# Scaling in place in PSUM, adding from there, and high halves of normalised chunks one slot later

## The chip, the cores and the metric

The kernel runs on one core of one Trainium2 chip. The metric is the device time of one execution in microseconds, lower is better. Three timed runs of the kernel before gave 2985.42, 2995.44 and 2998.70 us, a median of 2995.44 us.

## What is computed

Two attention layers, one after the other, on 8 images of 512 channels and 32 x 32 = 1024 positions, all in float32. Layer 0 has 8 heads of 64 channels, layer 1 a single head of 512 channels:

```python
# layer 0
xn  = group_norm(x, norm_w, norm_b)                 # 32 groups, eps 1e-5
qkv = einsum('oc,bchw->bohw', qkv_w, xn) + qkv_b    # split in q, k, v of 8 heads
w   = softmax(einsum('bct,bcs->bts', q * scale, k * scale))
h   = einsum('bts,bcs->bct', w, v)
x   = x + einsum('oc,bchw->bohw', proj_w, h) + proj_b
# layer 1
hn   = group_norm(x, gamma, beta)                   # 32 groups, eps 1e-6
q, k, v = (conv1x1(hn, w, b) for w, b in ...)
attn = softmax(einsum('bci,bcj->bij', q, k) * c ** -0.5)
out  = einsum('bcj,bij->bci', v, attn)
y    = x + conv1x1(out, proj_w, proj_b)
```

## The kernel before

Every matrix product runs in float16 on pairs: each float32 operand is kept as a high half (the value rounded to float16) and a low half (the rest), and a product is the three terms high x high, high x low and low x high, added in PSUM. So each operand made on the way (normalised input, q, k, v, probabilities, attention) costs a step that writes the high half and one that subtracts it and writes the low half. GpSimd (POOL) makes nearly all the low halves; ScalarE (ACT) makes the high halves of probabilities and stages, VectorE (DVE) those of the normalised input.

The work is laid out by hand in 8 batches of 72 slots. Each slot has one softmax unit of 128 query rows x 1024 keys: 64 slots belong to layer 0 of batch b, 8 slots (`L1_AT`, line 66: 28, 31, 36, 39, 44, 47, 52, 57) to layer 1 of batch b - 1. A unit goes through scores (PE, in three pairs of PSUM banks in turn), `row_max` and `row_bias` (DVE), `exponentials` (ACT), `split_hi` (ACT, a slot later), `split_lo` (POOL, two slots later), a DMA transpose (three slots later) and the second product: `pv0` for layer 0, five slots after every fourth unit, `nm1` and `pv1` for layer 1, six slots later.

Between the units PE computes other pieces, in the slots that the tables name: `qkv` fills, the projection of layer 0 (`PROJ_AT`, line 74: slots 70, 71, 0, 1 and 6, 7, 8, 9), `g` (`G_AT`, line 75: slots 18, 19, 19, 20 and 20 to 23) and `u` (slots 26 to 33) for layer 1, and small `gn` sums for the norms. All pieces take turns on two PSUM banks (`bank`), so a piece waits in `bank_free` (line 736) until the piece two before it has been read out: for a staged one when ACT has copied it (`staged`), for the others when DVE has (`evacuated`).

- `stage` (line 923, ACT): copies a `qkv`, `g`, `u` or `proj` piece from its bank, scaled and with its bias, to one of two staging buffers `stg`, and writes the high half of all but `proj`.
- `residual0` (line 1056, DVE, a slot later, at the end of the slot): adds the staged projection to x1 and takes the statistics for the norm of layer 1.
- `y_of_pv1` (line 1020, DVE): scales each of the four 128-column parts of a layer 1 output by the inverse row sums (`nrm`) into SBUF and adds it to x1 with the bias; `store_y` then writes it out.
- `norm_variances` (line 1095, DVE): small steps on 16 columns.
- The normalised input z: ACT `normalise` writes chunks of 128 x 512 to two buffers `zst` (`Z1_AT`, line 81: two chunks in each of slots 15 to 18; `Z0_AT`, line 86: one in each of 54 to 57, two in 60 and 61), DVE `z_his` (line 1077) the high half and POOL `z_los` (line 1190) the low half in the same slot. `normalise` waits for the low half of the chunk two before.

Each engine runs its own list in program order, slot after slot. On DVE a slot is: row maximum and bias, norm steps, inverse sums, the evacuations of pv0, nm1 and pv1, then `z_his`, then `residual0` of the slot before. On POOL: `split_lo`, the low half of the attention, `lo_of_stage` (line 1163), then `z_los`. On ACT: `split_hi` of the slot before, the exponential, `normalise`, `stage`.

Of the kernel before, what the change touches and what calls it, by code (L numbers as in the profile page):

```python
# [34 lines left out]
ALU = mybir.AluOpType  # L35
# [142 lines left out]
STAGE_NO = numbers("qkv", "proj", "g", "u")  # L178
STAGED = list(STAGE_NO)
SPLIT_NO = numbers("qkv", "g", "u")  # L180
# [4 lines left out]
PV1_BEFORE = {piece: sum(PIECE_NO[other] < i for other in PV1_NO) for piece, i in PIECE_NO.items()}  # L185
# [54 lines left out]
def build(nc, x, w, y, consts, scratch, scratch_b, scratch_wide):  # L240
    ctx = ExitStack()
    with ctx:
# [22 lines left out]
        pvsbuf = sb("pv_staging", 5 * P)  # L265
# [24 lines left out]
        pvs0 = pvsbuf[:, 0:4 * P].rearrange("p (k t) -> p k t", k=2)  # L290
        pvs1 = pvsbuf[:, 4 * P:5 * P]
# [284 lines left out]
        stg_hi, split_done, resid_done = sem("stg_hi"), sem("split_done"), sem("resid_done")  # L576
        nrm_copied, att_lo = sem("nrm_copied"), sem("att_lo")
        y_scaled, y_ready = sem("y_scaled"), sem("y_ready")
# [45 lines left out]
        with nc.Block() as block:  # L624

            @block.sync
            def _(sp):
# [42 lines left out]
                def store_y(b, u):  # L670
                    sp.wait_ge(y_ready, PV1_NO[("pv1", b, u)] + 1)
                    cols = slice((u - 1) * P, (u + 1) * P)
                    sp.dma_start(of_batch(y, b)[:, :, cols], x1[:, :, cols]).then_inc(y_stored[u // CT], DMA_INC)
# [52 lines left out]
            def _(pe):  # L726
# [22 lines left out]
                def scores0(k, b, p, tile):  # L749

                    nat = qk_nats[p % 2]
                    if tile == 0:
                        pe.wait_ge(split_done, SPLIT_NO[("qkv", b, p, 3)] + 1)
# [12 lines left out]
                def scores1(k, b, u):  # L766
                    pe.wait_ge(split_done, SPLIT_NO[("g", b, u // (TT // 2), CT - 1)] + 1)
# [16 lines left out]
                def pv0_piece(piece):  # L784
# [6 lines left out]
                    if q % QUARTERS == 0:  # L791
                        pe.wait_ge(split_done, SPLIT_NO[("qkv", b, p, 5)] + 1)
# [24 lines left out]
                def pv1_piece(piece):  # L817
                    _, b, u = piece
                    k = unit_no(1, b, u)
                    if u == 0:  # L820
                        pe.wait_ge(split_done, SPLIT_NO[("u", b, TT - 1)] + 1)
# [83 lines left out]
            def _(act):  # L905
# [17 lines left out]
                def stage(piece):  # L923
                    m = STAGE_NO[piece]
                    act.wait_ge(piece_done, PIECE_NO[piece] + 1)
                    if m >= 2:
                        before = STAGED[m - 2]
                        if before in SPLIT_NO:
                            act.wait_ge(split_done, SPLIT_NO[before] + 1)
                        else:  # L930
                            act.wait_ge(resid_done, RESID_NO[before] + 1)
                    scale, bias = QSC, None
# [3 lines left out]
                    if piece[0] == "proj":  # L936
                        scale, bias = out_scale[:, 0:1], b_out0[:, piece[3]:piece[3] + 1]
                    if piece[0] == "g":
                        bias = b_g[:, piece[3]:piece[3] + 1]
                    if bias is None:  # L940
                        nc.scalar.activation(stg[:, m % 2, :], bank(piece), ACT.Copy, scale=scale).then_inc(staged, 1)
# [319 lines left out]
```

## Time and profile before

| | |
|---|---|
| median of three runs | 2995.44 us (2985.42 to 2998.70) |
| the profiled execution | 2995.82 us, of which the span from first to last instruction is 2994.0 us |
| mean granted clock of TensorE | 0.956 of full |
| busy: PE, DVE, ACT, POOL | 89%, 49%, 61%, 62% of the span |
| HBM | 44 GB/s over the span |

The page gives totals of the whole span. The table by stretches and the timeline show where in it an engine idles; times in them are in us from the span's start. A number in square brackets at the end of a timeline row is how long the engine idled before that instruction, and who released it. L1033 is line 1033 of the kernel before.

### The profile page before, as it was taken

The numbers are of one execution on the slowest core, as the hardware profiler recorded it, in microseconds if no ns is written. First come the engines' busy times: TensorE is split into PE (matmuls) and PEld (weight loads), VectorE is DVE, ScalarE is ACT, GpSimd is POOL, SyncE is SP. The second block draws the span as 40 slices with busy tenths as digits, with TensorE's granted clock in tenths as the row PEclk, the third lists the DMA queues.
The fourth block names the chain that finished last, engine by engine and source line by source line (L and its number), as shares of the span: only waits on it lengthen the run. The fifth ranks groups of instructions, "written<-read, shape, count | busy, mean of one in ns | idle before, by whom it ended". The sixth has DMA issues, their size and how long they took to land.

```text
span 2994.0 us, 61652 instructions
## 1 busy us (share of the span) xinstructions
PE 2664.2 (89%) x25344; PEld 1679.4 (56%) x25344; DVE 1465.0 (49%) x2960; ACT 1822.2 (61%) x2576; POOL 1869.8 (62%) x1300
## 2 busy tenths in 40 slices
PE   8478699997999999998999989998999989999698
PEld 6345454665556655565546655566556655466346
DVE  4255464445634555355644456355643556345413
ACT  1286677556764667556775567655785567756331
POOL 0276778556775668656784668746785567755331
PEclk7588899999999999999999999999999999999899
DMA  5189897678876887778877688767977788668513
GB/s 188 60 152 197 149 183 152 135 138 181 152 151 140 164 160 151 152 143 164 166 144 152 141 169 149 152 141 153 177 154 141 140 176 153 134 119 149 111 29 71
DMA packets 1332376, 436.50 MB, mean 146 GB/s; under 512 B 1252608, under 2 KB 1301888, under 8 KB 1328640
## 3 DMA queue, kind: packets, MB, share of 16 engines
q1 hardware_dynamic: 1332096, 432.56, 72.7%
q8 instruction: 201, 3.29, 0.4%
q14 instruction: 79, 0.65, 0.1%
HBM read 107.40 MB, written 23.07 MB: 44 GB/s over the span
## 4 chain that ended last, share of the span: by engine, by line
PE 64%; DVE 11%; ACT 7%; issue 6%; POOL 6%; DMA 4%; POOLq 0%; ACTq 0%; DVEq 0%; SPq 0%
PE work L732 34%; PE work L806 11%; PE scores L732 10%; PE scores L759 7%; DVE small L982 4%; POOL probs_hl L1160 3%; DMA probs_t<-probs_hl 3%; ACT probs L911 3%; PE work L781 3%; DVE x_z L1081 2%; ACT z_staging L959 1%; ACT staging L943 1%; ACT probs_hl L921 1%; POOL att_u L1165 1%; DVE z L1081 1%
## 5 line engine op out<-in xcount | busy, mean ns | idle before, releaser
L1160 POOL TENSOR_TENSOR probs_hl<-probs,probs_hl 128x1024 f16<-128x1024 f32 x576 | 1230.5, 2144 | 148.2 <-ACT probs_hl L921 146.1
L911 ACT ACTIVATE probs<-scores,small 128x1024 f32<-128x1024 f32 x576 | 688.5, 1195 | 692.2 <-DVE small L987 689.6
L982 DVE TENSOR_REDUCE small<-scores 128x1 f32<-128x1024 f32 x576 | 701.2, 1217 | 669.9 <-PE scores L759 342.6
L921 ACT ACTIVATE probs_hl<-probs 128x1024 f16<-128x1024 f32 x576 | 603.4, 1048 | 36.5 <-DMA probs_t<-probs_hl 30.2
L759 PE MATMUL scores<-nat 64*128 64x512 f16 x3072 | 387.0, 386 | 99.2 <-ACT probs L911 96.4
L1171 POOL TENSOR_TENSOR att_u<-pv_staging,att_u 128x256 f16<-128x256 f32 (+1 forms) x171 | 99.2, 591 | 576.1 <-DVE pv_staging L1013 576.1
L732 PE MATMUL work<-probs_t,att_u 128*128 128x128 f16 x6144 | 373.2, 225 | 58.1 <-ACT staging L943 35.0
L806 PE MATMUL work<-probs_t,nat 128*64 128x256 f16 x6144 | 379.7, 283 | 47.7 <-DMA probs_t<-probs_hl 47.5
L732 PEld LDWEIGHTS work<-probs_t,att_u 128*128 128x128 f16 x6144 | 366.3, 101 | 62.7 <-ACT staging L943 38.2
L806 PEld LDWEIGHTS work<-probs_t,nat 128*64 128x64 f16 x6144 | 356.5, 115 | 52.9 <-issue 51.0
L732 PE MATMUL work<-z,wqkv_pair 128*128 128x512 f16 x1536 | 355.0, 383 | 20.2 <-issue 9.9
L732 PE MATMUL scores<-x_z,xin_g 128*128 128x512 f16 x1536 | 342.1, 379 | 0.0
L1165 POOL TENSOR_TENSOR nat<-staging,nat 128x512 f16<-128x512 f32 x192 | 226.0, 1177 | 176.7 <-ACT nat L947 176.1
L759 PEld LDWEIGHTS scores<-nat 64*128 64x128 f16 x3072 | 131.7, 95 | 318.3 <-ACT probs L911 104.2
L732 PEld LDWEIGHTS work<-z,wqkv_pair 128*128 128x128 f16 x1536 | 143.6, 98 | 208.6 <-issue 47.9
L732 PEld LDWEIGHTS scores<-x_z,xin_g 128*128 128x128 f16 x1536 | 147.9, 98 | 176.0 <-issue 4.4
L732 PE MATMUL work<-x_z,wide 128*128 128x512 f16 x768 | 173.0, 383 | 36.1 <-ACT staging L943 20.9
L1028 DVE SCALAR_TENSOR_TENSOR pv_staging<-work,small,norm_staging 128x128 f32<-128x128 f32 x128 | 44.4, 347 | 293.0 <-PE work L732 293.0
L732 PE MATMUL work<-wqkv_pair,z 128*128 128x128 f16 x3072 | 181.2, 219 | 0.0
L732 PEld LDWEIGHTS work<-wqkv_pair,z 128*128 128x128 f16 x3072 | 173.0, 98 | 10.0 <-issue 10.0
L732 PE MATMUL work<-wide,x_z 128*128 128x512 f16 x768 | 174.0, 382 | 4.8 <-DMA wide<-w_wide 4.8
L732 PE MATMUL work<-att_u,wide 128*128 128x512 f16 x768 | 172.8, 382 | 2.9 <-POOL att_u L1171 2.9
(111 smaller groups left out, 2454.5 us busy)
## 6 DMA issues: line engine op xcount, KB each, us to landing
wide<-w_wide SPq DMA_DIRECT2D x24, 1024.0 KB, 5.9
xin_g<-x SPq DMA_DIRECT2D x16, 1024.0 KB, 6.6
wqkv_pair<-w_pairs SPq DMA_DIRECT2D x32, 512.0 KB, 4.9
x_z<-x SPq DMA_DIRECT2D x16, 1024.0 KB, 6.3
y<-x_z SPq DMA_DIRECT2D x32, 512.0 KB, 3.7
z_staging<-x SPq DMA_DIRECT2D x56, 256.0 KB, 3.7
probs_t<-probs_hl SPq DMA_TRANSPOSE x576, 4.5
wqkv_pair<-w_pairs SPq DMA_DIRECT2D x32, 256.0 KB, 3.9
```

Source lines behind the costliest of these rows:

```text
L732: mm = nc.tensor.matmul(out, lhs(a), rhs(c), start=(i + k == 0), stop=(i == len(terms) - 1 and k == 2))
L759: mm = nc.tensor.matmul(scores[:, (k + head) % BANKS0, half, :], nat[rows, 0, a, tile * P:tile * P + P], nat[rows, 1, c, cols_of(half)], s ...
L781: return nc.tensor.matmul(out, row_inv[:, col:col + 1].broadcast_to([P, rows]), ident, start=True, stop=True)
L806: mm = nc.tensor.matmul(out[rows, 0:2 * P], v_cur[:, a, kt, rows], probs_t0[:, lowest:lowest + step + 1:step, head, c, kt, :], start=(kt + ...
L911: nc.scalar.activation(probs32[k % P32_SLOTS], scores[:, k % BANKS0, :, :].rearrange("p a t -> p (a t)"), ACT.Exp, bias=exp_bias[:, k % BA ...
L921: nc.scalar.activation(probs_hi[k % BOTH_SLOTS], probs32[k % P32_SLOTS], ACT.Copy).then_inc(hi_done, 1)
L982: v.tensor_reduce(neg_max[:, k % BANKS0:k % BANKS0 + 1], scores[:, k % BANKS0, :, :], AX.XY, ALU.max, negate=True).then_inc(neg_max_done, 1)
L1028: return v.scalar_tensor_tensor(homes[o % 2], bank(piece)[:, o * P:o * P + P], out_scale[:, 1:2], nrm[:, 0:P], ALU.mult, ALU.mult)
L1081: v.tensor_copy((z0, z1)[layer][:, 0, i % CT, cols_of(i // CT)], zst[:, n % 2, :]).then_inc(z_hi, 1)
L1160: g.tensor_tensor(probs_lo[k % BOTH_SLOTS], probs32[k % P32_SLOTS], probs_hi[k % BOTH_SLOTS], ALU.subtract).then_inc(lo_done, 1)
L1165: g.tensor_tensor(split_home(piece, 1), stg[:, STAGE_NO[piece] % 2, :], split_home(piece, 0), ALU.subtract).then_inc(split_done, 1)
L1171: last = g.tensor_tensor(lo, pvs0[:, PV0_NO[piece] % 2, cols], hi, ALU.subtract)
```

## The change

1. Projection pieces of layer 0 aren't staged any more. ACT scales them in place in their PSUM bank (`scale_proj`), and `residual0` adds x1 to the bank's contents. The bank is free when DVE has added (`resid_done`), not when ACT has copied. `residual0` moves from the end of DVE's slot to right behind `row_bias`.
2. `y_of_pv1` scales the four parts in place in PSUM, all four first, and then adds them to x1 from there. The bank is free after the eighth instruction instead of the sixth. The buffer `pvs1` and the semaphore `y_ready` go.
3. `norm_variances` keeps deviations and squares in the PSUM bank of the `gn` piece, with one more small instruction, and frees the bank at its end.
4. `z_his` and `z_los` run a slot later: `z_his` behind `row_bias` of the next slot, `z_los` behind `split_lo` and the attention's low half of the next slot, and `lo_of_stage` goes to the end of POOL's slot, behind `z_los`.

```diff
@@ bank_free (PE)
                         if before in STAGE_NO:
                             pe.wait_ge(staged, STAGE_NO[before] + 1)
+                        elif before in RESID_NO:
+                            pe.wait_ge(resid_done, RESID_NO[before] + 1)
                         else:
                             pe.wait_ge(evacuated, EVAC_NO[before] + 1)
@@ ACT
+                def scale_proj(piece):
+
+                    act.wait_ge(piece_done, PIECE_NO[piece] + 1)
+                    nc.scalar.activation(bank(piece), bank(piece), ACT.Identity, scale=out_scale[:, 0:1],
+                                         bias=b_out0[:, piece[3]:piece[3] + 1]).then_inc(proj_scaled, 1)
@@ y_of_pv1 (DVE), the new form
+                    for o in range(CT):
+                        v.scalar_tensor_tensor(part(o), part(o), out_scale[:, 1:2], nrm[:, 0:P], ALU.mult, ALU.mult)\
+                         .then_inc(y_scaled, 1)
+                    for o in range(CT):
                         xs = x1[:, o, u * P:u * P + P]
...
+                        dve.wait_ge(y_scaled, CT * n + o + 1)
+                        last = v.scalar_tensor_tensor(xs, part(o), b_out1[:, o:o + 1], xs, ALU.add, ALU.add)
+                    last.then_inc(evacuated, 1)
@@ residual0 (DVE)
-                    src = stg_of(piece)
+                    xs = x1[:, o, cols_of(half)]
                     dve.wait_ge(resid_loaded[half], (b + 1) * DMA_INC)
-                    v.tensor_tensor(x1[:, o, cols_of(half)], src, x1[:, o, cols_of(half)], ALU.add).then_inc(resid_done, 1)
+                    dve.wait_ge(proj_scaled, RESID_NO[piece] + 1)
+                    v.tensor_tensor(xs, bank(piece), xs, ALU.add).then_inc(resid_done, 1)
@@ norm_variances (DVE)
-                    v.tensor_scalar(neg_mean, bank(piece)[:, 0:CT], -0.25, None, ALU.mult).then_inc(evacuated, 1)
+                    v.tensor_scalar(neg_mean, bank(piece)[:, 0:CT], -0.25, None, ALU.mult)
+                    v.scalar_tensor_tensor(mean_dist, means, -0.25, part_mean, ALU.mult, ALU.add).then_inc(gn_chain, 1)
+                    gn_step(k, 2, v.scalar_tensor_tensor(dist, means, -0.25, part_mean, ALU.mult, ALU.add))
+                    gn_step(k, 3, v.tensor_tensor(squares, dist, mean_dist, ALU.mult))
+                    v.scalar_tensor_tensor(mean_dist, squares, T / 4.0, part_sq, ALU.mult, ALU.add).then_inc(evacuated, 1)
@@ DVE, order in a slot
                         row_bias(UNIT_NO[(b, s)], unit_at(b, s)[0])
+                    for piece in PIECES_AT.get(earlier(b, s, 1), ()):
+                        if piece in RESID_NO:
+                            residual0(piece)
+                    if has_l1(b):
+                        z_his(1, b - 1, Z1_AT.get(s - 1, ()))
+                    if has_next(b):
+                        z_his(0, b + 1, Z0_AT.get(s - 1, ()))
...
-                    if has_l1(b):
-                        z_his(1, b - 1, Z1_AT.get(s, ()))
-                    if has_next(b):
-                        z_his(0, b + 1, Z0_AT.get(s, ()))
-                    for piece in PIECES_AT.get(earlier(b, s, 1), ()):
-                        if piece in RESID_NO:
-                            residual0(piece)
@@ POOL, order in a slot
-                    for piece in PIECES_AT.get(earlier(b, s, 1), ()):
-                        if piece in SPLIT_NO:
-                            lo_of_stage(piece)
...
-                        z_los(1, b - 1, Z1_AT.get(s, ()))
+                        z_los(1, b - 1, Z1_AT.get(s - 1, ()))
...
-                        z_los(0, b + 1, Z0_AT.get(s, ()))
+                        z_los(0, b + 1, Z0_AT.get(s - 1, ()))
+                    for piece in PIECES_AT.get(earlier(b, s, 1), ()):
+                        if piece in STAGE_NO:
+                            lo_of_stage(piece)
```

## Rows read from the trace of the kernel before

**Rows 1.** The page, part 1: busy time of each engine.

```profile
PE 2664.2 (89%) x25344; PEld 1679.4 (56%) x25344; DVE 1465.0 (49%) x2960; ACT 1822.2 (61%) x2576; POOL 1869.8 (62%) x1300
```

**Rows 2.** Stretches: length; busy PE, PEld, DVE, ACT, POOL; clock; DMA share; GB/s.

```profile
444.00:785.00 341.00, 313.76 (x3111) 197.75 (x3111) 175.50 (x359) 221.67 (x315) 229.85 (x161) 0.98 0.78 153
...
444.00:455.00 11.00, 10.31 (x114) 6.58 (x114) 6.39 (x17) 7.04 (x11) 6.10 (x6) 1.00 0.75 184
455.00:490.00 35.00, 28.47 (x290) 17.56 (x288) 20.40 (x34) 29.25 (x43) 33.91 (x30) 1.00 0.70 130
...
670.00:706.00 36.00, 25.46 (x253) 15.40 (x250) 22.93 (x43) 25.99 (x37) 28.11 (x19) 0.97 0.78 169
720.00:745.00 25.00, 20.05 (x180) 10.52 (x180) 14.66 (x25) 20.87 (x29) 20.34 (x13) 1.00 1.06 228
```

**Rows 3.** Timeline of PE, slots 56 to 63: start, duration, what, idle before.

```profile
677.93 1.47 PE L759 MATMUL scores<-nat 64*128 64x512 f16 x12 [1.48 <-ACT probs L911]
...
679.65 5.52 PE L732 MATMUL work<-probs_t,att_u 128*128 128x128 f16 x96
...
694.90 1.47 PE L759 MATMUL scores<-nat 64*128 64x512 f16 x12 [2.42 <-ACT probs L911]
...
705.93 7.93 PE L732 MATMUL work<-probs_t,att_u 128*128 128x128 f16 x96 [6.64 <-ACT staging L943]
```

**Rows 4.** Timeline of ACT and DVE, slots 56 to 62.

```profile
676.58 1.20 ACT L911 ACTIVATE probs<-scores,small 128x1024 f32<-128x1024 f32 x1 [0.93 <-DVE small L987]
...
678.48 1.05 ACT L921 ACTIVATE probs_hl<-probs 128x1024 f16<-128x1024 f32 x1
...
698.95 1.20 ACT L911 ACTIVATE probs<-scores,small 128x1024 f32<-128x1024 f32 x1 [0.52 <-DVE small L987]
...
704.00 1.20 ACT L911 ACTIVATE probs<-scores,small 128x1024 f32<-128x1024 f32 x1 [1.39 <-DVE small L987]
...
678.61 0.43 DVE L1081 CAST z<-z_staging 128x512 f16<-128x512 f32 x1 [2.00 <-ACT z_staging L959]
678.96 1.22 DVE L982 TENSOR_REDUCE small<-scores 128x1 f32<-128x1024 f32 x1
680.21 0.21 DVE L987 TENSOR_SCALAR small<-small 128x1 f32<-128x1 f32 x1
```

**Rows 5.** Timeline of DVE at slot 58, an addition of `y_of_pv1`.

```profile
686.32 2.22 DVE L1033 SCALAR_TENSOR_TENSOR x_z<-norm_staging,small,x_z 128x128 f32<-128x128 f32 x1
```

**Rows 6.** Tile views: count, duration in ns min/median/max, first and last start.

```profile
L1028 DVE SCALAR_TENSOR_TENSOR pv_staging<-work,small,norm_staging x128: 335/350/353, 568.4 to 2989.5; 128x128 f32<-128x128 f32 x128
L1033 DVE SCALAR_TENSOR_TENSOR x_z<-norm_staging,small,x_z x128: 334/346/2217, 569.2 to 2990.3; 128x128 f32<-128x128 f32 x128
L1060 DVE TENSOR_TENSOR x_z<-staging,x_z x64: 680/1064/1902, 393.5 to 2829.3; 128x512 f32<-128x512 f32 x64
L1081 DVE CAST z<-z_staging x64: 414/427/2372, 120.9 to 2425.0; 128x512 f16<-128x512 f32 x64
```

**Rows 7.** Timeline of POOL and PE, slots 16 to 19.

```profile
466.35 2.13 POOL L1160 TENSOR_TENSOR probs_hl<-probs,probs_hl 128x1024 f16<-128x1024 f32 x1
...
469.25 2.45 POOL L1196 TENSOR_TENSOR x_z<-z_staging,x_z 128x512 f16<-128x512 f32 x2
...
466.91 2.75 PE L732 MATMUL work<-z,wqkv_pair 128*128 128x512 f16 x12 [0.98 <-DVE pv_staging L1013]
...
471.80 5.34 PE L732 MATMUL work<-x_z,wide 128*128 128x512 f16 x24 [0.74 <-issue]
...
480.12 2.76 PE L732 MATMUL work<-x_z,wide 128*128 128x512 f16 x12 [2.98 <-ACT staging L943]
```

**Rows 8.** Timeline at slots 9 and 10: staging, the two fills, the residual.

```profile
437.71 0.77 ACT L943 ACTIVATE staging<-work,small 128x512 f32<-128x512 f32 x1
...
438.79 5.35 PE L732 MATMUL work<-z,wqkv_pair 128*128 128x512 f16 x24
...
440.28 1.90 DVE L1060 TENSOR_TENSOR x_z<-staging,x_z 128x512 f32<-128x512 f32 x1
```

More of the change, by code:

```diff
@@ L184 @@
 PV1_NO = numbers("pv1")
-PV1_BEFORE = {piece: sum(PIECE_NO[other] < i for other in PV1_NO) for piece, i in PIECE_NO.items()}
 UNIT_SLOT = {}
@@ L670, in store_y @@
                 def store_y(b, u):
-                    sp.wait_ge(y_ready, PV1_NO[("pv1", b, u)] + 1)
+                    sp.wait_ge(evacuated, EVAC_NO[("pv1", b, u)] + 1)
                     cols = slice((u - 1) * P, (u + 1) * P)
@@ L926, in stage @@
                     if m >= 2:
[L927 to L932, printed above, removed]
+                        act.wait_ge(split_done, m - 1)
+                    bias = None
                     if piece[0] == "qkv" and piece[3] < 4:
@@ L973, in _ @@
                             stage(piece)
+                        if piece in RESID_NO:
+                            scale_proj(piece)
             @block.vector
@@ L998, in nrm_free @@
                         dve.wait_ge(evacuated, EVAC_NO[piece])
-                    if PV1_BEFORE[piece] > 0:
-                        dve.wait_ge(y_ready, PV1_BEFORE[piece])
                 def att_of_pv0(piece):
@@ L1045, in y_of_pv1, with part @@
-                    dve.wait_ge(y_scaled, 5 * n + 4)
-                    scaled(3).then_inc(evacuated, 1)
-                    dve.wait_ge(y_scaled, 5 * n + 5)
-                    added(2)
-                    dve.wait_ge(evacuated, EVAC_NO[piece] + 1)
-                    added(3).then_inc(y_ready, 1)
-                def stg_of(piece):
-                    dve.wait_ge(staged, STAGE_NO[piece] + 1)
-                    return stg[:, STAGE_NO[piece] % 2, :]
+                    def part(o):
+                        return bank(piece)[:, o * P:o * P + P]
@@ L1097, in norm_variances @@
                     dve.wait_ge(piece_done, PIECE_NO[piece] + 1)
-                    v.tensor_scalar(neg_mean, bank(piece)[:, 0:CT], -0.25, None, ALU.mult).then_inc(evacuated, 1)
+                    sums, dist, squares = (bank(piece)[:, 16 * i:16 * i + 16].rearrange("p (c s) -> p c s", c=CT)
+                                           for i in range(3))
+                    means = sums[:, 0].rearrange("p (c s) -> p c s", s=1).broadcast_to([P, CT, 4])
+                    v.tensor_scalar(neg_mean, bank(piece)[:, 0:CT], -0.25, None, ALU.mult)
[3 more added lines that the diff above has]
+                    v.scalar_tensor_tensor(mean_dist, squares, T / 4.0, part_sq, ALU.mult, ALU.add).then_inc(evacuated, 1)
                     dve.wait_ge(evacuated, EVAC_NO[piece] + 1)
-                    gn_step(k, 1, v.tensor_tensor(mean_dist, part_mean, neg_mean.rearrange("p (c s) -> p c s", s=1)
-                                                  .broadcast_to([P, CT, 4]), ALU.add))
-                    gn_step(k, 2, v.tensor_tensor(mean_dist, mean_dist, mean_dist, ALU.mult))
-                    gn_step(k, 3, v.scalar_tensor_tensor(mean_dist, mean_dist, T / 4.0, part_sq, ALU.mult, ALU.add))
                     v.tensor_reduce(spread, mean_dist, AX.X, ALU.add).then_inc(gn_in, 1)
```

52 lines of the change are left out of this document (16 added, 36 removed).

## The prediction, made before the changed kernel was run

> **What bounds the kernel.** I read the page's busy line first: TensorE (PE) is busy 89% of the span, no other engine over 62% [rows 1]. So what counts is where PE still idles. The second view is the table by stretches, cut at the places where the PE timeline has gaps. The kernel repeats itself: eight batches of 72 slots, about 341 us each in the table, and six of them hold all the work (layer 0 of a batch, layer 1 of the batch before, the normalisation of the next one). Such a period has 341.00 us with PE busy 313.76, so 27.2 us idle [rows 2]. Its parts: 0.69 us in 444:455 and 6.53 us in 455:490 (35.00 less 28.47), 10.54 us in 670:706 (36.00 less 25.46), 4.95 us in 720:745 [rows 2]; shorter gaps make the other 4.5. Elsewhere PE never stops, and an edit there moves nothing unless it makes PE wait. The third view is the timeline of the two worst stretches, to see who is late.
>
> *Stretch 670:706 (slots 54 to 63; z0, the normalised input of the next batch, is made).* PE waits three times: 1.48 us for an exponential (slot 56), 2.42 us for another (slot 60), 6.64 us for the staging of slot 62, which frees the work bank that the layer 1 product of slot 63 writes [rows 3]. ACT is late because of a loop through VectorE (DVE): exponential at 676.58, normalised chunk, DVE cast of its high half at 678.61, only then the row maximum of the next slot at 678.96, bias, next exponential. ACT has nothing to do for 0.93 us in each turn [rows 4]. The loop is in the program order of DVE: `z_his` of slot s stands before `row_max` of slot s+1, and waits for ACT. Second, at slot 58 an addition of the layer 1 output takes 2.22 us [rows 5], against a median of 0.35 [rows 6], while POOL runs a low-half subtraction; this happens once in each of the six full periods. The tile view tells who suffers: the scaling (L1028, PSUM and SBUF in) lies within 335 to 353 ns over 128 instructions, the addition (L1033, both inputs in SBUF) goes from 334 to 2217, the residual (L1060, both in SBUF) from 680 to 1902, the cast (L1081, SBUF to SBUF) from 414 to 2372 [rows 6]. Only DVE instructions that read two SBUF tensors, or copy SBUF to SBUF, are held up beside POOL.
>
> *Stretch 444:490 (slots 11 to 20; z1, the normalised layer 1 input, is made).* Here POOL is busy 33.91 of 35.00 us [rows 2]: the low halves of the probabilities, of the stages and of z follow each other without a gap, a split of 2.13 us and a pair of z low halves of 2.45 [rows 7]. PE waits for the stages, 0.74 us and 2.98 us among them [rows 7].
>
> **The change part by part.**
>
> *Additions from PSUM (L1060, L1033, the variance steps).* The instruction counts stay but for one more small one per norm, which costs about 0.2 us (the bias, as small, takes 0.21 [rows 4]), 16 times, with PE busy on a second product beside it: nothing. What goes is the hold-up: each of these reads at most one tensor from SBUF afterwards. At slot 58 that is 2.22 - 0.35 = 1.9 us of DVE time on the chain [rows 5, 6]. At slot 10 the residual took 1.90 instead of 0.68, 1.2 us ahead of the next row maximum [rows 6, 8]; PE sees 0.69 us of it, the idle of 444:455 [rows 2]. Writing into PSUM is in no row of before, for DVE or ACT. Nearest: L1028 reads PSUM at a median of 350 ns, L1033 reads SBUF at 346, so the memory makes 4 ns [rows 6]; ACT's staging from PSUM takes 0.77 us [rows 8]. I take the same durations; bounds are 0.1 us either way per instruction, 0.4 us on a layer 1 output, which matters at slot 58 alone: 6 x 0.4 = 2.4 us.
> A page speaks against the additions from PSUM. The Trainium skill (VectorE: DVE Perf Modes, the TRN2 errata) gives a PSUM source 120 fixed cycles against 58 from SBUF at 0.96 GHz, 65 ns more per instruction. By that the four additions of slot 58 take 0.26 us longer and the total would lose 1.6 us in six periods. The medians of L1028 and L1033 above don't show the difference [rows 6], so I leave it out of the sum.
>
> *Banks held longer.* A projection bank is freed by `residual0` (DVE, slot s+1, after that slot's row maximum) and no longer by ACT's staging in slot s. The tightest case is slot 9: staging starts at 437.71 and takes 0.77, row maximum and bias end near 440.3, the addition without hold-up ends at 440.28 + 0.68 = 440.96, and the second of the two fill pieces that start at 438.79 (5.35 for both, so 441.47) needs the bank [rows 8]. 0.5 us to spare: cost nothing, and if the cover goes, a few tenths at each of the 2 or 3 tight places, up to 1.5 us in a period. DVE now waits for ACT's scaling ahead of `invert_sums`, the pv0 evacuation and the next row maximum; in these slots PE is the late one, so nobody waits. The layer 1 bank is freed after eight instructions instead of six, 0.5 us later, with at least one piece of 2.7 us (half of 5.35 [rows 8]) in between: nothing.
>
> *z high halves a slot later.* On DVE the order becomes row maximum of s+1, bias, then the casts of slot s. The row maximum no longer waits for ACT, so ACT's 0.93 us in each turn of the z0 loop can go: exponential to end of the split is 678.48 + 1.05 - 676.58 = 2.95 us against 3.88 with the 0.93 of idle [rows 4]. POOL sets a floor: a split of 2.13 and a z low half of 1.22 (half a pair [rows 7]) make 3.35 a slot, so 0.5 of each turn remains. On PE: the exponential of slot 56 comes one turn's 0.93 earlier and the wait of 1.48 falls to 0.5 (gain 0.9). The wait of 2.42 for slot 60's exponential loses the 1.9 us of slot 58. Before the staging of slot 62 ACT idled 0.52 and 1.39 us for row maxima behind casts [rows 4]; the next normalised chunks now wait for low halves that come a slot later, so I take 1.4 of the 1.9. Sum 4.2 us. A cast of z0 is held up now and then (the range of L1081, rows 6), so I take 4.0 a period, six periods: 24 us. The batch before the first full period has the loop too, without layer 1: 4 turns of 0.5, 2 us.
> In the z1 stretch the same move costs. POOL now does the pair of z low halves after the split of the slot following it. POOL has no gap to lose, so its total stays, but chunk 3 is ready one split later, 473.8 for 471.7, and the first g piece, which starts at 471.80 and waits for just that [rows 7], starts 2.1 us later. Of this the 0.98 us that the piece at 466.91 waited [rows 7] comes back, since the pv0 of slot 16 is evacuated ahead of a row maximum instead of behind it and the piece after it no longer waits. The later stages come about 1.2 us later: net 1.2 lost less 0.7 won at slot 10, 0.5 us in seven periods: 3.5 us back. `lo_of_stage` moves behind the z low halves on POOL; only slots 16 to 19 have both, and it is in that count. No DMA is moved: SP's stores wait for `evacuated` in place of `y_ready`, raised at the same instruction.
>
> *Unchanged:* the 4.95 in 720:745 (splits and transposes after slot 63).
>
> **Sum.** 24 + 2 - 3.5 = 22.5 us. The profiled execution took 2995.8 us (span 2994.0), the median of the three timed is 2995.4. 2995.8 - 22.5 = 2973 us, 0.75% under the median.
>
> **The rivals.**
> A, *more*: after the 6.64 us of idle the granted clock is halved and the layer 1 product of slot 63 takes 7.93 us; the same 96 matmuls took 5.52 at slot 58 [rows 3]. If the shorter gap keeps the full clock (2.4 GHz), 2.41 x 6 = 14.5 us more go, and with z1 neutral 3.5: 2955. For: a wait of 2.98 us in z1 left the clock at 1.00 [rows 2, 7]. Against: I leave a gap of 5 us.
> B, *no change*: ACT is paced by POOL's low halves, not by the row maximum; then the turn of 3.88 stays and only slot 58 gives 6 x 1.9 = 11 us, while z1 loses a whole split less the 0.7 at slot 10, 1.4 x 7 = 10. 2995. If the additions were held up beside POOL all the same, it is this case or worse. For: POOL's 97% in z1. Against: in 670:706 POOL is busy 28 of 36 us [rows 2].
> C, *slower*: POOL stands at the z low halves, in program order, until DVE has done the casts, and these now come behind a row maximum that needs scores PE hasn't yet made. It decides where ACT's normalised chunk is ready before PE's scores. In z1, where POOL sets the pace, each of four slots then loses a row maximum with bias, 1.43 us (1.22 and 0.21 [rows 4]), and one cast held up, some 0.6: 8.1 a period, 57 in seven. 2995.8 - 26 + 57 = 3027. The projection banks would add to it. Against: in z1 the scores of a slot pair are ready ahead of need, as PE itself is the one that waits.
> The Trainium skill (SBUF — State Buffer, Who interferes with whom) says that a cast in the 2-port mode and a GpSimd instruction lock each other out for a whole instruction and that the first to issue wins; a moved cast that falls behind a split would then wait up to a split. In z1 the trace agrees: casts there show it at nearly every slot, and case C holds it.
>
> **How the numbers follow.** Forecast 0.48 (2962 to 2984), A 0.18 (2944 to 2962), B 0.22 (2982 to 3008), C 0.12 (3009 to 3035). The predicted time is the likeliest case's, 2973. From A's lower end to B's upper end leaves out C and a little: 2944 to 3008. What a measurement here can tell from no change is 0.5%, 15 us: faster means under 2980.5, nearly all of the first two cases, 0.65; same 0.23; slower, over 3010.4, 0.12.
>
> **What would show it.** L1060's and L1033's successors without a long tail (maximum within 0.1 us of the median); no 2.2 us instruction at slot 58. ACT's idle of 0.93 in slots 55 to 58 gone. PE idle in the z0 stretch 6.5 us or so for 10.5, the longest gap about 5 us. In z1 the first g piece waits about 3 us, for POOL's z low half. PE still without gaps around the projection pieces; a wait there for `residual0` would be the bank. It is wrong if POOL shows idle ahead of the z low halves (C), if ACT waits at the normalised chunks for POOL (B), or if the clock stays full after the gap (A).

## The result, and the profile after

The changed kernel takes 2950.50 us (median of four, 2947.12 to 2957.58) against 2994.78 of the kernel before (four, 2985.42 to 2998.70): a ratio of 0.985, 95% interval 0.9815 to 0.9886. That is 44 us, 1.5%, and twice the 22.5 us forecast; the time lies inside the range given. The same kernel timed again on another chip gave 0.9838 (0.9817 to 0.9859).

The profiled execution took 2957.58 us, its span is 2955.8 with a mean granted clock of 0.952 (0.956 before). The page's first part, engine by engine:

```profile
PE 2670.0 (90%) x25344; PEld 1678.9 (57%) x25344; DVE 1435.6 (49%) x2976; ACT 1818.0 (62%) x2576; POOL 1861.4 (63%) x1300
```

Against [rows 1] DVE is busy for 29.4 us less and ACT and POOL hardly change; what counts is PE's idle time. It was 2994.0 - 2664.2 = 329.8 us and is 2955.8 - 2670.0 = 285.8: 44.0 us less. PE's busy time grew by 5.8 us with the same 25344 instructions, so part of what the waits gave went into slower matmuls. The span fell by 38.2.

Where: both kernels cut at the starts of the same PE instructions, from slot 12 of batch 1 to slot 12 of batch 2, then its parts: slots 12 to 15, 16 to 25, 26 to 53, 54 to 59, 60 to 63, 64 to the end. The stretches of the kernel before (columns as in [rows 2]):

```profile
444.07:789.09 345.02, 317.78 (x3129) 199.42 (x3129) 179.41 (x364) 225.13 (x320) 232.49 (x162) 0.99 0.79 154
444.07:458.46 14.39, 12.18 (x145) 8.38 (x145) 8.20 (x22) 10.47 (x16) 9.49 (x8) 1.00 0.74 172
458.46:512.26 53.80, 48.78 (x408) 26.73 (x409) 26.60 (x44) 43.11 (x64) 49.45 (x41) 1.00 0.80 150
...
663.70:688.31 24.61, 23.13 (x308) 17.63 (x306) 15.29 (x33) 15.36 (x21) 16.83 (x11) 1.00 0.82 179
688.31:713.79 25.48, 16.42 (x149) 11.34 (x148) 12.74 (x26) 16.55 (x23) 18.08 (x13) 0.87 0.81 145
```

And of the kernel after:

```profile
438.46:776.44 337.98, 318.00 (x3130) 198.02 (x3130) 174.66 (x365) 224.40 (x321) 231.36 (x162) 0.98 0.80 157
438.46:452.09 13.63, 12.11 (x146) 8.34 (x146) 7.71 (x20) 10.17 (x16) 9.50 (x8) 1.00 0.72 171
452.09:507.18 55.09, 51.11 (x408) 27.45 (x409) 27.01 (x44) 43.12 (x64) 49.47 (x41) 0.94 0.75 145
...
657.37:680.94 23.57, 23.13 (x308) 17.63 (x306) 16.85 (x38) 15.04 (x21) 16.95 (x11) 1.00 0.94 198
680.94:701.32 20.38, 15.65 (x150) 10.57 (x148) 12.46 (x21) 16.33 (x23) 18.66 (x13) 0.92 0.94 169
```

Slots 12 to 15 lost their 0.69 us (14.39 to 13.63). Slots 54 to 63 fell from 24.61 + 25.48 to 23.57 + 20.38, 6.1 us less. The z1 stretch, 16 to 25, grew from 53.80 to 55.09 although PE's idle in it fell from 5.02 to 3.98: its matmuls took 2.33 us longer, at a mean clock of 0.94 in place of 1.00. With the same cuts in all batches, worked out from the starts of the PE rows, the six full periods (slots 0 to 71 of batches 1 to 6) changed like this (forecast beside it, us):

| slots | forecast | after | 
|---|---|---|
| 12 to 15 | -4.2 | -4.5 |
| 16 to 25 (z1) | +7.2 | +5.4 |
| 54 to 63 (z0) | -24 | -33.7 |
| all others | 0 | +3.0 |
| batch 0 | -2 | -6.4 |
| batches 7 and 8 | +0.5 | -2.5 |

PE's timeline in the z0 stretch, to be held against [rows 3]:

```profile
670.56 1.47 PE L758 MATMUL scores<-nat 64*128 64x512 f16 x12 [0.44 <-ACT probs L910]
...
672.28 5.52 PE L729 MATMUL work<-probs_t,att_u 128*128 128x128 f16 x96
...
685.33 1.47 PE L758 MATMUL scores<-nat 64*128 64x512 f16 x12 [0.22 <-ACT probs L910]
...
694.22 7.16 PE L729 MATMUL work<-probs_t,att_u 128*128 128x128 f16 x96 [4.51 <-ACT staging L936]
```

The three waits (for the exponentials of slots 56 and 60, and for the staging of slot 62) were 1.48, 2.42 and 6.64 us and are 0.44, 0.22 and 4.51: 5.37 us less in this batch. In batches 2, 3 and 6 of the kernel before the longest was only 5.0 us; the matmuls ahead of it ran slower there, and the stretch from the scores to the product is 11.02 us in all six. So PE's idle in slots 54 to 63 fell by 27.0 us in six periods, and the other 6.7 of the 33.7 are shorter busy time. Behind the longest wait the 96 matmuls still take 7.16 us where they take 5.52 at slot 58. ACT and DVE in the same slots, against [rows 4, 5]. ACT first:

```profile
669.23 1.19 ACT L910 ACTIVATE probs<-scores,small 128x1024 f32<-128x1024 f32 x1
...
672.06 1.19 ACT L910 ACTIVATE probs<-scores,small 128x1024 f32<-128x1024 f32 x1
```

DVE, timeline of slot 58:

```profile
672.62 1.21 DVE L982 TENSOR_REDUCE small<-scores 128x1 f32<-128x1024 f32 x1
673.86 0.21 DVE L987 TENSOR_SCALAR small<-small 128x1 f32<-128x1 f32 x1
674.08 0.89 DVE L1062 CAST z<-z_staging 128x512 f16<-128x512 f32 x1
...
677.84 1.14 DVE L1028 SCALAR_TENSOR_TENSOR work<-work,small,norm_staging 128x128 f32<-128x128 f32 x4 [2.61 <-PE work L729]
678.89 1.12 DVE L1033 SCALAR_TENSOR_TENSOR x_z<-work,small,x_z 128x128 f32<-128x128 f32 x4
679.92 1.22 DVE L982 TENSOR_REDUCE small<-scores 128x1 f32<-128x1024 f32 x1
```

Exponentials follow each other in 2.83 us (672.06 - 669.23) with no idle in between, where a turn took 3.88. The cast stands behind the row maximum. The eight instructions of the layer 1 output take 2.08 us to the next row maximum. The tile views, with the lines that answer to [rows 6]:

```profile
L1028 DVE SCALAR_TENSOR_TENSOR work<-work,small,norm_staging x256: 347/351/361, 562.0 to 2951.0; 128x128 f32<-128x128 f32 x128
L1033 DVE SCALAR_TENSOR_TENSOR x_z<-work,small,x_z x256: 339/341/344, 563.1 to 2952.0; 128x128 f32<-128x128 f32 x128
L1041 DVE TENSOR_TENSOR x_z<-work,x_z x64: 679/692/693, 387.7 to 2789.1; 128x512 f32<-128x512 f32 x64
L1062 DVE CAST z<-z_staging x64: 412/899/2345, 121.1 to 2391.1; 128x512 f16<-128x512 f32 x64
```

Scaling in place costs 351 ns, the addition from PSUM never more than 344 (2217 before), the residual never more than 693 (1902 before). The casts of z0, which still go from SBUF to SBUF, are held up more than before: a median of 899 ns for 427. 42 of the 64 run beside one of POOL's splits, where 1 did, but the next row maximum no longer waits for ACT's chunk through them. The Trainium skill (VectorE: DVE Perf Modes, the TRN2 errata) has 120 fixed cycles for a PSUM source and 58 for SBUF; an estimate from that is 65 ns more for each instruction. The medians disagree: 341 ns from PSUM and SBUF against 346 from SBUF twice.

PE's timeline in the z1 stretch, against [rows 7]:

```profile
462.07 1.47 PE L758 MATMUL scores<-nat 64*128 64x512 f16 x12
467.52 10.66 PE L729 MATMUL work<-x_z,wide 128*128 128x512 f16 x36 [3.98 <-POOL x_z L1180]
478.12 1.47 PE L758 MATMUL scores<-nat 64*128 64x512 f16 x12
```

The first g piece waits 3.98 us for POOL's low half, as forecast in kind (about 3), and the waits of 0.98 and 2.98 us are gone. But 36 matmuls take 10.66 us, where 24 took 5.34 [rows 7], that is 8.0 for 36: 2.6 us went to the clock, whose granted level is 0.50 from 467.52 to 473.00, that is 1.2 GHz.

### The profile page after: what moved, and what is told of

Same layout as the page of the kernel before. It is cut to its first block, busy times and chain, and to the rows that moved or that the text cites. A ratio compares the mean times of both kernels' runs of the same rounds, so it can differ in the third digit from the quotient of the medians.

```text
span 2955.8 us, 61604 instructions
## 1 busy us (share of the span) xinstructions
PE 2670.0 (90%) x25344; PEld 1678.9 (57%) x25344; DVE 1435.6 (49%) x2976; ACT 1818.0 (62%) x2576; POOL 1861.4 (63%) x1300
## 4 chain that ended last, share of the span: by engine, by line
PE 68%; POOL 11%; ACT 5%; DVE 5%; issue 4%; DMA 3%; POOLq 0%; ACTq 0%; DVEq 0%; SPq 0%
PE work L729 37%; PE work L805 11%; PE scores L729 10%; PE scores L758 8%; POOL probs_hl L1144 6%; DMA probs_t<-probs_hl 3%; PE work L780 3%; ACT probs L910 2%; DVE small L982 2%; POOL x_z L1180 1%; POOL nat L1149 1%; ACT probs_hl L920 1%; ACT staging L936 1%; POOL att_u L1149 1%; POOL att_u L1155 1%
## 5 line engine op out<-in xcount | busy, mean ns | idle before, releaser
L920 ACT ACTIVATE probs_hl<-probs 128x1024 f16<-128x1024 f32 x576 | 603.3, 1047 | 36.1 <-DMA probs_t<-probs_hl 30.1
L1155 POOL TENSOR_TENSOR att_u<-pv_staging,att_u 128x256 f16<-128x256 f32 (+1 forms) x171 | 91.9, 548 | 559.2 <-DVE pv_staging L1011 559.1
L729 PE MATMUL work<-z,wqkv_pair 128*128 128x512 f16 x1536 | 354.3, 383 | 12.8 <-issue 9.9
L729 PEld LDWEIGHTS work<-z,wqkv_pair 128*128 128x128 f16 x1536 | 143.6, 98 | 198.5 <-issue 40.4
L729 PE MATMUL work<-x_z,wide 128*128 128x512 f16 x768 | 187.8, 407 | 39.1 <-POOL x_z L1180 28.5
L1028 DVE SCALAR_TENSOR_TENSOR work<-work,small,norm_staging 128x128 f32<-128x128 f32 x256 | 72.6, 352 | 295.2 <-PE work L729 295.2
```

The source lines that it names most:

```text
L729: mm = nc.tensor.matmul(out, lhs(a), rhs(c), start=(i + k == 0), stop=(i == len(terms) - 1 and k == 2))
L920: nc.scalar.activation(probs_hi[k % BOTH_SLOTS], probs32[k % P32_SLOTS], ACT.Copy).then_inc(hi_done, 1)
L1028: v.scalar_tensor_tensor(part(o), part(o), out_scale[:, 1:2], nrm[:, 0:P], ALU.mult, ALU.mult)\
L1155: last = g.tensor_tensor(lo, pvs0[:, PV0_NO[piece] % 2, cols], hi, ALU.subtract)
```

## The experiments

The runs went to three chips, each with its own runs of the kernel before (medians 2999.24, 2998.93 and 3000.95 us); so kernels are compared by their ratios to it. The changed kernel again, as the base for the others: 2951.26 us, 0.9838 (0.9817 to 0.9859).

> The changed kernel unaltered, as the measure for the three beside it on this chip. Its ratio to the kernel before should be 0.985 again, within 0.002; the six full periods win between slots 54 and 64 what they won before, 5.6 us each, and the rest moves by a few us with where the granted clock is halved.

**Parts 1 to 3 alone** (PSUM; both z steps in their old slots and places). Edit: the diff shown above without the last two hunks but for the residual's place.

> The changed kernel with the z high and low halves back in their own slot (and the stages' low halves ahead of them on GpSimd): scaling in place and adding from PSUM alone. Theory T (both parts matter, the order of the casts more): the 0.76 us at slots 12 to 16 stays won in seven periods (5) and the 1.9 us of the long addition at slot 58 in six (11), so about 2978 us; the idle of ScalarE of 0.93 us in front of the exponentials of slots 55 to 58 is back. Rival R (the gain between slots 60 and 64, 4.5 us a period, is all hold-up of two-input additions): 5 + 27, about 2962 us.

Measured: 2980.03 us, 0.9933 (0.9908 to 0.9957), the theory's 2978. PE's timeline, the same three waits:

```profile
671.22 1.47 PE L758 MATMUL scores<-nat 64*128 64x512 f16 x12 [1.48 <-ACT probs L910]
...
685.99 1.47 PE L758 MATMUL scores<-nat 64*128 64x512 f16 x12 [0.22 <-ACT probs L910]
...
697.01 7.80 PE L729 MATMUL work<-probs_t,att_u 128*128 128x128 f16 x96 [6.63 <-ACT staging L936]
```

The PSUM parts shorten the wait for slot 60's exponential (2.42 to 0.22) and nothing of the other two. Slots 12 to 15 are 4.5 us shorter in six periods here, as in the changed kernel, and unchanged with the order alone and with the layer 1 output alone (the next two runs). So that gain comes from parts 1 and 3; the forecast puts it down to the residual, and no run tells the two apart.

**The order alone** (part 4 on the kernel before).

```diff
@@ DVE, behind row_bias
+                        z_his(1, b - 1, Z1_AT.get(s - 1, ()))
+                    if has_next(b):
+                        z_his(0, b + 1, Z0_AT.get(s - 1, ()))
...
-                        z_his(1, b - 1, Z1_AT.get(s, ()))
-                    if has_next(b):
-                        z_his(0, b + 1, Z0_AT.get(s, ()))
@@ POOL, lo_of_stage ahead of the z low halves goes
-                        z_los(1, b - 1, Z1_AT.get(s, ()))
+                        z_los(1, b - 1, Z1_AT.get(s - 1, ()))
...
-                        z_los(0, b + 1, Z0_AT.get(s, ()))
+                        z_los(0, b + 1, Z0_AT.get(s - 1, ()))
+                    for piece in PIECES_AT.get(earlier(b, s, 1), ()):
+                        if piece in SPLIT_NO:
+                            lo_of_stage(piece)
```

> The kernel before with the order of the z halves alone changed (high halves behind the next slot's row maximum, low halves a slot later, the stages' low halves last). T: wins 1.04 us at slots 54 to 58 and about 2.6 of the 4.5 at 60 to 64 in six periods (22), some 6 in the first batch, and gives 0.9 back in the z1 stretch seven times (6): about 2973 us; an addition of 2.2 us at slot 58 is still there or has moved. R: only the 1.04 and the first batch, less the 6: about 2989 us.

Measured: 2968.27 us, 0.9888 (0.9865 to 0.9911), for the theory's 2973. The same waits:

```profile
673.83 1.47 PE L759 MATMUL scores<-nat 64*128 64x512 f16 x12 [0.44 <-ACT probs L911]
...
691.12 2.73 PE L759 MATMUL scores<-nat 64*128 64x512 f16 x12 [2.74 <-ACT probs L911]
...
700.01 7.16 PE L732 MATMUL work<-probs_t,att_u 128*128 128x128 f16 x96 [2.87 <-ACT staging L943]
```

The first wait is the order's alone (0.44), the second isn't shortened by it (2.74 for 2.42). The stretch from the scores that wait for slot 60's exponential to slot 63's product shows the order's second effect cleanly: 705.93 - 694.90 = 11.03 us before [rows 3], 697.01 - 685.99 = 11.02 with the PSUM parts, 700.01 - 691.12 = 8.89 with the order, 694.22 - 685.33 = 8.89 with both. That is 2.14 us, where the forecast had 1.4. In four of the six periods the clock does something else here than in the batch shown. PE's timeline in batch 2:

```profile
1032.12 2.41 PE L759 MATMUL scores<-nat 64*128 64x512 f16 x12 [2.81 <-ACT probs L911]
...
1041.01 5.53 PE L732 MATMUL work<-probs_t,att_u 128*128 128x128 f16 x96 [2.87 <-ACT staging L943]
```

The slow matmuls (scores 2.41 us for 1.47) stand behind slot 60's wait, where the stretch to the product stays 8.89 us all the same, and the product takes 5.53.

**The layer 1 output in place alone** (part 2 on the kernel before; the new form of `y_of_pv1` in the diff above).

> The kernel before with the layer 1 output alone scaled in place and added from PSUM. T: the addition of 2.2 us at slot 58 becomes 0.35, 1.9 us in six periods: about 2984 us, and nothing changes outside slots 58 to 64. R: 4 us a period, about 2970 us. If writing in place cost VectorE time (0.1 us an instruction), the output's eight instructions would take 2.5 us or more against 2.1.

Measured: 2989.38 us, 0.9969 (0.9957 to 0.9982). The wait for slot 60's exponential is 0.22 us here too, the two others stay at 1.48 and 6.64. So that wait was the held-up additions and nothing else: the eight instructions took 689.50 - 685.21 = 4.29 us before, two of them held up, 0.65 and 2.22 us. The DVE rows of the kernel before, at slot 58:

```profile
685.21 0.35 DVE L1028 SCALAR_TENSOR_TENSOR pv_staging<-work,small,norm_staging 128x128 f32<-128x128 f32 x1 [0.66 <-PE work L732]
...
685.74 0.65 DVE L1033 SCALAR_TENSOR_TENSOR x_z<-pv_staging,small,x_z 128x128 f32<-128x128 f32 x1
...
689.50 1.21 DVE L982 TENSOR_REDUCE small<-scores 128x1 f32<-128x1024 f32 x1
```

This run also gives a warning. In batch 0, which has no layer 1 work, its profile is 3.1 us shorter than that of before. No instruction there is touched; what differs is where PE is at its lower clock (its idle there is within 0.3 us). Differences of that size in one batch are no effect of a change.

**z1 back in its own slot** (the changed kernel, `z_his(1, ...)` and `z_los(1, ...)` with `Z1_AT.get(s, ())`, the former at the end of DVE's slot again, `lo_of_stage` ahead of them on POOL again, and so ahead of z0's low halves too).

> The changed kernel, but the z1 halves (slots 15 to 18) in their own slot again and the stages' low halves ahead of them; z0 stays a slot later. T: the late z1 low halves cost, the wait of 4 us and the halved clock at the first g piece go, 0.9 us a period: about 2944 us. Rival: putting the row maximum ahead of the casts is worth as much in z1 as in z0, and taking it back costs 1 to 2 us a period: 2957 to 2965 us.

Measured: 2968.3 us, 0.9889 (0.9863 to 0.9915), 0.5% above the changed kernel. My theory, that the late z1 costs time, fell. In the profiles the six periods are 6.3 us longer: 1.9 in z1, where the waits of 0.99 and 2.98 us are back, and 3.6 in slots 58 to 63. The latter I hadn't foreseen. POOL's timeline in slot 61 of this kernel shows the cause:

```profile
689.16 1.16 POOL L1149 TENSOR_TENSOR nat<-staging,nat 128x512 f16<-128x512 f32 x1 [0.64 <-ACT nat L939]
690.27 2.26 POOL L1180 TENSOR_TENSOR z<-z_staging,z 128x512 f16<-128x512 f32 x2
```

And ACT's timeline, which waits for these low halves:

```profile
691.46 0.81 ACT L957 ACTIVATE z_staging<-xin_g,small 128x512 f32<-128x512 f32 x1 [0.25 <-POOL z L1180]
692.57 0.81 ACT L957 ACTIVATE z_staging<-xin_g,small 128x512 f32<-128x512 f32 x1 [0.30 <-POOL z L1180]
```

POOL stands 0.64 us for a staged high half and does its low half first. In the changed kernel the z low halves come first, ACT has no such wait, and slot 63's product waits 4.51 us instead of 5.27:

```profile
696.15 6.80 PE L729 MATMUL work<-probs_t,att_u 128*128 128x128 f16 x96 [5.27 <-ACT staging L936]
```

So `lo_of_stage` at the end of the slot is itself worth 0.8 us a period in z0: from the scores to the product it is 696.15 - 686.49 = 9.66 us here against 8.89. As the run moves `lo_of_stage` and z1 together, the 0.5% isn't the price of z1's place alone; z1's own part in the profiles is the 1.9 us.

**The residual late** (the changed kernel, `residual0` at the end of DVE's slot as before, now holding the bank).

> The changed kernel with the residual addition at the end of VectorE's slot, where it was, though it frees the projection's bank now. Theory (the bank is on the path, and the early place is what hides it): in slots 0 and 8 the addition comes behind the evacuation of a second product, the projection piece of that slot waits some 2 us for its bank, twice a period, 7 periods: 25 us or so slower than the changed kernel, about 2976 us, with idle of TensorE in slots 0 to 10 where there is none now. Rival: PE has spare pieces enough, no change.

Measured: 2975.95 us, 0.993 (0.9907 to 0.9953). PE's timeline at slots 0 and 8:

```profile
392.17 5.35 PE L729 MATMUL work<-att_u,wide 128*128 128x512 f16 x24 [1.91 <-DVE x_z L1041]
...
424.96 5.35 PE L729 MATMUL work<-att_u,wide 128*128 128x512 f16 x24 [1.97 <-DVE x_z L1041]
```

The bank is the risk that the forecast named. With the residual behind the row maximum the changed kernel shows no such wait in the six full periods, and a single one of 1.23 us in the last batch; at the end of the slot it costs 0.9% (0.993 against 0.9838), some 28 us, more than half of what the change gains.

**z1's low halves first on POOL** (the changed kernel, `z_los(1, b - 1, Z1_AT.get(s - 1, ()))` ahead of `split_lo`).

> The changed kernel with the z1 low halves ahead of the probabilities' low half in GpSimd's slot (still a slot later than the normalising). Theory T (chunk 3 waits for one split too many): the first g piece starts 2 us earlier, its wait of 4.0 us becomes 2, 0.5 to 1.5 us a period won in the end, as GpSimd is full and the rest comes later: about 2943 us. Rival (case C of the prediction): GpSimd now stands at the casts with the split behind it, idle before the z low halves, 1 us or more a slot: 2960 to 2980 us.

Measured: 2947.69 us, 0.9828 (0.9807 to 0.9849), not told apart from the changed kernel. The g piece's wait falls from 3.98 to 1.90 us, and waits for ACT's staging of 1.83 and 0.98 us come back in slots 19 and 20. In the profile the z1 stretch still comes out 1.3 us a period shorter.

**Discarded matmuls into PE's waits** (the changed kernel; 15, 10 and 13 of them ahead of the first g piece, the first layer 1 product and the one of slot 63). In the pieces of the other two, `bank_free` moved ahead of their other waits. The one of slot 63:

```diff
@@ nm1_piece (PE)
                     bank_free(piece)
+                    if u == TT - 1:
+                        for _ in range(BUSY[2]):
+                            spread_inverse(bank(piece)[:, 0:P], row_cols(1, u).start, P)
                     spread_inverse(bank(piece)[:, 0:P], row_cols(1, u).start, P).then_inc(piece_done, 1)
```

> The changed kernel with extra matmuls, whose results are overwritten, in the three long waits of TensorE: 15 ahead of the first g piece (slot 18), 10 ahead of the first layer 1 product (slot 34), 13 repetitions of the norm broadcast of slot 63. They compute nothing of the output. Theory K (after a wait of some 4 us the clock is halved, and the matmuls behind it lose 1.6 to 2.5 us): the clock stays full there, 7 x 2.2 + 6 x 1.8 + 3 x 1.6 = 31 us less than the changed kernel at best, and at least half of it, so 2920 to 2935 us. Rival: the late engine behind each wait sets the end, and what the product takes is hidden by the next wait: no change. If the extra matmuls delay the real ones: some us more.

Measured: 2939.30 us (2932.45 to 2943.79), 0.9795 (0.9773 to 0.9817). Against the changed kernel's 2951.26 on the same chip that is 12 us: the direction of the theory (at least half of 31 us), not its size, and not the nothing of the rival. In z1 the pieces ran at full clock, but the wait for ACT's staging came back (1.87 us ahead of the piece of slot 19), and it took most of that gain. So the filling of slot 63 was run by itself:

> The changed kernel with the 13 extra broadcasts ahead of the layer 1 product of slot 63 alone; they write the bank's unused columns again and nothing of the output depends on them. Theory (the halved clock behind the longest wait is a cost of its own, and what it gives back ends as time): the product of slot 63 goes from about 7.16 us to 5.53, 1.6 us in seven or eight periods, 11 to 13 us, so this alone gives nearly all of the 12 us that the three fillings gave: about 2940. Rival (the fillings in slots 18 and 34 carry part of it): 2944 to 2947. Rival (the clock only moves its slow stretch elsewhere): the same as the changed kernel, 2951.

Measured: 2933.03 us (2932.28 to 2942.37), 0.9789 (0.9764 to 0.9814). Against the changed kernel's ratio of 0.9838 that is 0.0049, some 15 us, and it isn't told apart from the three fillings. In the profiles the z0 stretch gains the same with one filling as with three. The other two take 5.2 us more out of slots 16 to 53, but slots 0 to 11 are 7.4 us longer with them, and no run here shows why. PE's timeline:

```profile
683.50 3.29 PE L781 MATMUL work<-ident_gavg,small 128*128 128x128 f32 x28
688.39 5.54 PE L730 MATMUL work<-probs_t,att_u 128*128 128x128 f16 x96 [1.60 <-ACT staging L944]
```

The product takes 5.54 us, and the filling doesn't delay it: the stretch from the scores (679.50) is still 8.89 us. Slots 60 to 63 are 11.3 us shorter in six periods than in the changed kernel.

**Both together** (three fillings and z1's low halves first).

> The version with three fillings, and the low halves of z1 ahead of the split on POOL. Theory (in z1 ACT's staging is the pace, and the order of POOL moves the wait from one piece to another): the same as with the fillings alone, within 3 us, about 2938. Rival (with the clock full in z1, the chunk ready one split earlier is worth its time): 0.5 to 1 us a period less, 2932 to 2935.

Measured: 2926.53 us (2920.38 to 2928.08), 0.9749 (0.9723 to 0.9775), the fastest of all: 2.5% under the kernel before, and by the ratios 0.0089, some 27 us, under the changed one. This speaks against the theory (no more than the fillings alone), though the intervals of the two ratios just touch (0.9773 to 0.9817 for the fillings, on another chip). In the profiles this kernel's six periods are 12.5 us shorter than with the fillings alone: 6.0 of it in z1, and 6.2 in slots 0 to 11, where nothing was edited and PE's idle is within 0.3 us; that part is no effect of the order. The stretches of this kernel, cut as above, slots 16 to 25 and 60 to 63:

```profile
447.42:500.76 53.34, 51.80 (x423) 28.17 (x424) 27.45 (x44) 43.32 (x64) 49.41 (x41) 1.00 0.80 155
...
674.51:693.26 18.75, 16.92 (x174) 11.84 (x173) 12.48 (x21) 16.32 (x23) 17.03 (x13) 1.00 0.98 166
```

Both run at a mean clock of 1.00. The z1 stretch takes 53.34 us for the changed kernel's 55.09, the z0 stretch 18.75 for 20.38. The groups of PE by line, for the layer 1 products, in the changed kernel (count | busy us, mean ns | idle before):

```profile
L729 PE MATMUL work<-probs_t,att_u 128*128 128x128 f16 x6144 | 373.5, 225 | 50.2 <-ACT staging L936 27.0 <-POOL att_u L1149 20.2 <-DMA probs_t<-probs_hl 2.2
```

and in this one:

```profile
L730 PE MATMUL work<-probs_t,att_u 128*128 128x128 f16 x6144 | 353.7, 220 | 13.2 <-ACT staging L944 9.6 <-POOL att_u L1157 2.8
```

The same 6144 matmuls are busy for 19.8 us less (353.7 already with the fillings alone). (The idle time before them fell because the discarded matmuls stand in it.)

## Why the prediction was right in its mechanism and wrong in its size

- **Where PE idles, and why: right.** In the six full periods the stretches named hold the effect; all the others together grew by 3.0 us, and PE's idle is only 0.6 of that. The batches at the ends are another matter (below).
- **The hold-up: right.** Additions from PSUM are never held up beside POOL. At slot 58 the term was 1.9 us and measured 2.20 (2.42 to 0.22, from part 2 alone): I counted one held-up addition, and the one ahead of it, 0.65 for 0.34, was held up as well.
- **PSUM as slow as SBUF: right.** 351 and 341 ns against 350 and 346. The residual's place and the bank: right, no wait in the full periods, and 0.5 us to spare was enough.
- **The z0 loop: right, its size off.** Slot 56's wait gave 1.04 for 0.9. I kept 0.5 us of idle in each turn because a split and a z low half make 3.35 us on POOL; the turn became 2.83 us. POOL itself does take that time (its splits start at 668.99 and 672.37), but it falls behind ACT for the four slots and has caught up by 681.3, where it idles 1.36 us, so it didn't pace them. POOL's timeline there:

```profile
668.99 2.31 POOL L1144 TENSOR_TENSOR probs_hl<-probs,probs_hl 128x1024 f16<-128x1024 f32 x1
671.26 1.14 POOL L1180 TENSOR_TENSOR z<-z_staging,z 128x512 f16<-128x512 f32 x1
672.37 2.31 POOL L1144 TENSOR_TENSOR probs_hl<-probs,probs_hl 128x1024 f16<-128x1024 f32 x1
```

- **The failed step is the term for the staging of slot 62, "I take 1.4 of the 1.9"**, and the sum with it. It measured 2.14 us, 12.8 in six periods for 8.4, the largest error of the z0 sum. The normalised chunks didn't wait for low halves that come a slot later, because `lo_of_stage` had left its place ahead of them; I had written that only slots 16 to 19 have both, and slot 61 has both too (9.66 - 8.89, so 0.8 us of the 2.14, from the experiment on z1). The 1.4 that are left are what I had forecast for the row maxima. In time the three waits gave 5.37 us a period, 32.3 in all, where I added up 4.2 and took 4.0. Shorter products behind the last wait make the other 1.4 (7.16 for 7.93 us in batch 1; 44.5 for 45.9 in all six), 33.7 us for 24.
- **z1: priced as a loss, measured about neutral.** With slot 12 I had +3.0 us in six periods, and it came to +0.8. The g piece does start late, 3.98 us of wait. But I let the later stages come 1.2 us late, and instead both waits for staging vanished: PE's idle fell by 1.0. The loss that is there is another one, 2.3 us of slower matmuls, which I hadn't priced. Taking the move back, with `lo_of_stage`, costs 0.5% in the timed runs.
- **Batches 0, 7 and 8** gave 8.9 us for 1.5; 3.1 of it is clock placement that the kernel with part 2 alone shows as well. What makes the rest no run here shows.
- **Rivals.** *More* has the time (2955, 2944 to 2962) but by luck and not by its main reason: the clock did not stay full behind slot 63's wait (the products gave 1.4 us for its 14.5), and mean clock fell. Its other part, z1 neutral, came close (+0.8). With the order alone, where that wait is 2.87 us, the product does run at 5.53 us in four of six periods, so its reason can hold behind a shorter wait than this change leaves. *No change* is refuted: ACT's turns lost their idle although POOL is as busy as before. *Slower* is refuted as well, by POOL's groups of the z low halves:

```profile
L1180 POOL TENSOR_TENSOR z<-z_staging,z 128x512 f16<-128x512 f32 x64 | 77.0, 1213 | 17.8 <-DVE z L1062 17.8
L1180 POOL TENSOR_TENSOR x_z<-z_staging,x_z 128x512 f16<-128x512 f32 x64 | 75.2, 1192 | 3.9 <-DVE x_z L1062 3.9
```

POOL waits for casts 17.8 us in all for z0 and 3.9 for z1; in the kernel before it was 35.8 and 3.9.

The sum: 9.7 us more in z0, 2.2 in z1, 7.4 in the batches at the ends, less 3.0 in the other slots: 16.3 in all, and 22.5 + 16.3 = 38.8 against the 38.2 of the spans (0.6 lies ahead of the first slot). That the timed runs give 44 and not 38 I can only put beside the profiled execution, which was the slowest of the four (2957.58 against 2947 to 2951); in the repeat the span is 41.9 us shorter than before, 32.9 of it in z0.

The parts alone make 0.67% and 1.12%, together 1.8%, and 1.5 to 1.6% as one change. The intervals don't tell whether that difference is real, but the traces show one that is. In slots 54 to 63 of six periods the PSUM parts alone take off 13.4 us and the order alone 26.9, together 40.4, and the changed kernel 33.7. The products of slot 63 take 36.1 us in all with the order alone and 44.5 with both: once slot 60's wait is gone, PE comes earlier to the last wait, which is 4.51 us instead of 2.87, and the lower clock falls on the product.

## What to carry to other kernels

When a producer's cast or copy waits for another engine in a program order, put it behind the reduction that feeds the next turn, if that reduction doesn't wait for it; but count every step that changes places on the third engine too, as one of them (here the low halves of the stages) gave over a third of the gain at the last wait. Where GpSimd is busy beside it, take the second SBUF operand off the VectorE instructions on the path, and free the PSUM bank early. Once the longest wait can't be removed, look at the first matmuls behind it: if they run at the lower clock, discarded matmuls into a free bank in that wait can be worth more than another microsecond off it (11.3 us in six periods here).

## What the runs showed that I had not expected

- The clock takes back part of what a shorter wait gives. PE's idle fell by 44.0 us and its busy time rose by 5.8. After waits of 3.98 and 4.51 us the next matmuls run at 1.2 GHz for a time (36 matmuls 10.66 us for 8.0, 96 matmuls 7.16 for 5.5). With 13 discarded broadcasts in the wait of slot 63 the product's stretch has a granted clock of 1.00, all at 2.4 GHz, and 0.5% of the time goes. Where the slow matmuls stand ahead of a wait for another engine they cost nothing: with the order alone the scores behind slot 60's wait take 2.41 us for 1.47, and the stretch to the product stays 8.89.
- A removed wait may be worth less as long as the clock falls: z1's low halves first changed the ratio by 0.0010 by themselves (0.9838 to 0.9828, inside the error) and by 0.0046 with the fillings (0.9795 to 0.9749, on different chips, intervals 0.9773 to 0.9817 and 0.9723 to 0.9775). Whether the one depends on the other is open: in the profiles both steps shorten z1 by much the same, 7.8 and 6.0 us in six periods.
- Writing a DVE result back into the PSUM bank it was read from costs nothing over SBUF (351 ns for 350): four such instructions and the four additions behind them follow each other every 0.26 us.
- DVE casts from SBUF to SBUF moved behind a row maximum met POOL's splits more often, 899 ns in the median for 427. The Trainium skill (SBUF — State Buffer, Who interferes with whom) has a cast in a 2-port mode and a GpSimd instruction lock each other out for whole instructions; the trace agrees, up to 2345 ns, and the additions with one operand in PSUM are free of it (344 ns at most).
